# Second norm and its modulation on VectorE in two instructions, with the row kept in plain order until it is scaled

## The diff under test

VectorE now subtracts the mean and multiplies by the modulation's scale in one instruction, ahead of the scan of tile g+4, and multiplies by the inverse deviation and adds the shift in a second one, between the scans and the quotient. ScalarE's activation, GpSimd's multiply and add, and GpSimd's computation of the offset go. The modulation rows and the normalised row stay in plain order; the pair order is made where the row is multiplied by the inverse block scales, which now writes to `scaled_row`, the first 512 columns of `tq`. The roundings of the hidden halves, which had used `tq` for their intermediate, now write it in place, and the row's writes it to `hx`.

```diff
@@ quantise
-                by = to_pairs(raw) if pairs else plain(raw)
+                by = to_pairs(raw) if pairs and not plain_raw else plain(raw)
                 ins = nc.vector.tensor_reduce(a.rearrange("p (g i) -> p g i", i=2), by, AX.X, ALU.max, apply_absolute_value=True)
...
+            elif k == 4 and plain_raw:
+                ins = nc.vector.tensor_tensor(to_pairs(src), plain(raw), plain_scale(r), ALU.mult)
             elif k == 4:
                 ins = nc.vector.tensor_tensor(cols(src), cols(raw), spread(r), ALU.mult)
...
+        scaled_row = tq[:, 0:H]
@@ norm_factors
+        def inverse_deviation(eng, st, s, done):
             nc.gpsimd.tensor_scalar(st[:, 8:9], st[:, 7:8], EPS, None, ALU.add).then_inc(s, 1)
             eng.wait_ge(s, reg(eng, done(1)))
             nc.gpsimd.tensor_tensor(st[:, 9:10], st[:, 8:9], mhalf[:, :], ALU.pow).then_inc(s, 1)
+
+        def norm_factors(eng, st, s, done):
+            inverse_deviation(eng, st, s, done)
             eng.wait_ge(s, reg(eng, done(2)))
             nc.gpsimd.tensor_scalar(st[:, 11:12], st[:, 6:7], st[:, 9:10], -1.0, ALU.mult, ALU.mult).then_inc(s, 1)
@@ set-up of the modulation rows
-                if m in (3, 4):
-                    row, src = to_pairs(row), plain(src)
@@ GpSimd
-                            pool.wait_ge(o_s, nth(pool, o_s, later(n2, -1)))
-                        norm_factors(pool, st2, o_p, lambda k: count(o_p, n2, k))
+                            pool.wait_ge(aff_v, nth(pool, aff_v, later(n2, -1)))
+                        inverse_deviation(pool, st2, o_p, lambda k: count(o_p, n2, k))
...
-                    if runs(n2):
-
-                        if runs(p4):
-                            pool.wait_ge(wkv_v, nth(pool, wkv_v, p4, 9))
-                        pool.wait_ge(o_s, nth(pool, o_s, n2))
-                        nc.gpsimd.tensor_tensor(hx[:, :], hx[:, :], tab[:, 2, :], ALU.mult).then_inc(aff_p, 1)
-                        pool.wait_ge(aff_p, nth(pool, aff_p, n2, 1))
-                        nc.gpsimd.tensor_tensor(hx[:, :], hx[:, :], tab[:, 3, :], ALU.add).then_inc(aff_p, 1)
@@ ScalarE
-                        square(sqx[:, :], hx[:, :]).then_inc(xq_s, 1)
+                        square(sqx[:, :], scaled_row).then_inc(xq_s, 1)
...
-                    if runs(n2):
-
-                        if runs(n):
-                            act.wait_ge(xq_v, nth(act, xq_v, n, 6))
-                        act.wait_ge(o_p, nth(act, o_p, n2))
-                        nc.scalar.activation(to_pairs(hx[:, :]),
-                                             plain(x2[:, n2[1] % 4, :]), ACT.Identity,
-                                             scale=st2[:, 9:10], bias=st2[:, 11:12]).then_inc(o_s, 1)
@@ VectorE
                         quantise(dve, k, h2[:, 0, :], h2[:, 0, :], sq, NBH, 0, h2l[:, 0, 0, :], h2l[:, 1, 0, :],
-                                 hq_v, lambda k: count(hq_v, g, k), pairs=True, inv_ps=ps_inv[0], ...
+                                 hq_v, lambda k: count(hq_v, g, k), tmp=h2[:, 0, :], pairs=True, inv_ps=ps_inv[0], ...
...
-                        quantise(dve, k, hx[:, :], hx[:, :], sqx, NB, 2, hxl[:, 0, :], hxl[:, 1, :],
-                                 xq_v, lambda k: count(xq_v, n, k), pairs=True, inv_ps=ps_inv[2], ...
+                        quantise(dve, k, scaled_row, hx[:, :], sqx, NB, 2, hxl[:, 0, :], hxl[:, 1, :],
+                                 xq_v, lambda k: count(xq_v, n, k), tmp=hx[:, :], pairs=True, plain_raw=True, inv_ps=ps_inv[2], ...
...
                     if runs(n) and not ends(g):
                         finish_row()
+                    if runs(n2):
+
+                        if runs(n):
+                            dve.wait_ge(xq_v, nth(dve, xq_v, n, 6))
+                        dve.wait_ge(o_v, nth(dve, o_v, n2))
+                        nc.vector.scalar_tensor_tensor(hx[:, :], x2[:, n2[1] % 4, :], st2[:, 6:7], tab[:, 2, :],
+                                                       ALU.subtract, ALU.mult).then_inc(aff_v, 1)
                     if runs(p4):
                         wkv_product(p4)
                         for k in range(2):
                             for u in range(2):
                                 wkv_scan(p4, k, u)
+                    if runs(n2):
+                        dve.wait_ge(o_p, nth(dve, o_p, n2))
+                        dve.wait_ge(aff_v, nth(dve, aff_v, n2, 1))
+                        nc.vector.scalar_tensor_tensor(hx[:, :], hx[:, :], st2[:, 9:10], tab[:, 3, :],
+                                                       ALU.mult, ALU.add).then_inc(aff_v, 1)
+                    if runs(p4):
                         wkv_quotient(p4)
```

More of the change, by code:

```diff
@@ L144, in rwkv_swiglu_kernel @@
         rwh_s, rwl_p = sem("rwh_s"), sem("rwl_p")
-        o_t, o_v, o_p, o_s = sem("o_t"), sem("o_v"), sem("o_p"), sem("o_s")
+        o_t, o_v, o_p = sem("o_t"), sem("o_v"), sem("o_p")
         bias_p = sem("bias_p")
-        aff_p = sem("aff_p")
+        aff_v = sem("aff_v")
         xq_v, xq_s, xq_p = sem("xq_v"), sem("xq_s"), sem("xq_p")
@@ L158, in rwkv_swiglu_kernel @@
                kvr_t: 3, exp_s: 2, cin_p: 2, cout_p: 2, wkv_v: 12, rwh_s: 1, rwl_p: 1,
-               o_t: 1, o_v: 4, o_p: 3, o_s: 1, aff_p: 2, bias_p: 1, xq_v: 8, xq_s: 1, xq_p: 3, xt_in: 16,
+               o_t: 1, o_v: 4, o_p: 2, aff_v: 2, bias_p: 1, xq_v: 8, xq_s: 1, xq_p: 3, xt_in: 16,
                gu_t: 4, sg_s: 4, h2_v: 4, hq_v: 16, hq_s: 2, hq_p: 6, ht_in[0]: 32, ht_in[1]: 32, dn_t: 1, fin_v: 1, fin_p: 1}
@@ L346, in paired_scale, with quantise @@
             return v.rearrange("p (g i) -> p g i", i=2).unsqueeze(2).to_broadcast([P, v.shape[1] // 2, BLOCK, 2])
-        def quantise(eng, k, src, raw, sq, nb, slot, hi, lo, s, done, tmp=None, grid=None, ready=None, pairs=False, inv_ps=None):
+        def quantise(eng, k, src, raw, sq, nb, slot, hi, lo, s, done, tmp=None, grid=None, ready=None, pairs=False, inv_ps=None, plain_raw=False):
             n = nb * BLOCK
@@ L428, in aggregate @@
             nc.vector.bn_aggr(st[:, 6:8], st[:, 0:6]).then_inc(s, 1)
-        def norm_factors(eng, st, s, done):
+        def inverse_deviation(eng, st, s, done):
             nc.gpsimd.tensor_scalar(st[:, 8:9], st[:, 7:8], EPS, None, ALU.add).then_inc(s, 1)
@@ L811, in step @@
                             sp.wait_ge(bias_p, nth(sp, bias_p, n))
-                            sp.wait_ge(aff_p, nth(sp, aff_p, n))
+                            sp.wait_ge(aff_v, nth(sp, aff_v, n))
                         sp.dma_start(tab[:, 0:4, :], mod_of(t + (j + 2) // SEQ)[:, 0:4, :].to_broadcast([P, 4, H])
@@ L1064, in q0 @@
                         quantise(dve, k, h2[:, 0, :], h2[:, 0, :], sq, NBH, 0, h2l[:, 0, 0, :], h2l[:, 1, 0, :],
-                                 hq_v, lambda k: count(hq_v, g, k), pairs=True, inv_ps=ps_inv[0], ready=lambda: dve.wait_ge(hq_p, nth(dve, hq_p, g, 3)))
+                                 hq_v, lambda k: count(hq_v, g, k), tmp=h2[:, 0, :], pairs=True, inv_ps=ps_inv[0], ready=lambda: dve.wait_ge(hq_p, nth(dve, hq_p, g, 3)))
                     def q1(k):
                         quantise(dve, k, h2[:, 1, :], h2[:, 1, :], sq, NBH, 1, h2l[:, 0, 1, :], h2l[:, 1, 1, :],
-                                 hq_v, lambda k: count(hq_v, g, 8 + k), pairs=True, inv_ps=ps_inv[1], ready=lambda: dve.wait_ge(hq_p, nth(dve, hq_p, g, 6)))
+                                 hq_v, lambda k: count(hq_v, g, 8 + k), tmp=h2[:, 1, :], pairs=True, inv_ps=ps_inv[1], ready=lambda: dve.wait_ge(hq_p, nth(dve, hq_p, g, 6)))
                     def qx(k):
-                        quantise(dve, k, hx[:, :], hx[:, :], sqx, NB, 2, hxl[:, 0, :], hxl[:, 1, :],
-                                 xq_v, lambda k: count(xq_v, n, k), pairs=True, inv_ps=ps_inv[2], ready=lambda: dve.wait_ge(xq_p, nth(dve, xq_p, n)))
+                        quantise(dve, k, scaled_row, hx[:, :], sqx, NB, 2, hxl[:, 0, :], hxl[:, 1, :],
+                                 xq_v, lambda k: count(xq_v, n, k), tmp=hx[:, :], pairs=True, plain_raw=True, inv_ps=ps_inv[2], ready=lambda: dve.wait_ge(xq_p, nth(dve, xq_p, n)))
                     def finish_row():
@@ L1115, in step @@
                     if runs(n):
-                        dve.wait_ge(aff_p, nth(dve, aff_p, n))
+                        dve.wait_ge(aff_v, nth(dve, aff_v, n))
                         if runs(n5):
```

## What the kernel has to compute

```python
def _layernorm(x, axis=-1, eps=1e-05):
    m = jnp.mean(x, axis=axis, keepdims=True)
    v = jnp.var(x, axis=axis, keepdims=True)
    return (x - m) / jnp.sqrt(v + eps)
...
    def fp4_quant_dequant(x):                     # blocks of 16 along the row
        xb = x.reshape(shape[:-1] + (shape[-1] // BLOCK, BLOCK))
        scale = jnp.max(jnp.abs(xb), axis=-1, keepdims=True) / 6.0
        scale = jnp.maximum(scale, jnp.float32(1e-12))
        xn = xb / scale
        idx = jnp.searchsorted(_MID, jnp.abs(xn))
        q = _GRID[idx] * jnp.sign(xn) * scale
        return q.reshape(shape)
...
    h = _layernorm(x, axis=-1) * (1 + ca) + sa
    x = x + ga * attn(h)                          # k, v, r projections, scan over time, Wo
    h = _layernorm(x, axis=-1) * (1 + cb) + sb
    x = x + gb * ffn(h)                           # silu(gate) * up, then down, all FP4-rounded
```

## Baseline

| | |
|---|---|
| time, median of 3 | 2270.93 us (2267.63 to 2271.45) |
| profiled execution | 2268.67 us, span 2266.9 us |
| PE busy | 2145.0 us, 95% of the span |
| DVE busy | 2077.6 us, 92% |
| ACT busy | 1338.2 us, 59% |
| POOL busy | 1246.6 us, 55% |
| chain that ended last | PE 85%, DVE 6%, issue 3%, ACT 3%, POOL 2%, DMA 1% |

### Its profile

How to read it: one execution, slowest core, us unless ns; L and a number is a source line. 1 busy time by engine, 2 the same in 40 slices (tenths; PEclk the granted TensorE clock), 3 DMA queues, 4 the chain that set the end, 5 groups by cost and what they waited for, 6 DMA issues and landing times.

```text
span 2266.9 us, 51035 instructions
## 1 busy us (share of the span) xinstructions
PE 2145.0 (95%) x14272; PEld 1400.7 (62%) x14272; DVE 2077.6 (92%) x3238; ACT 1338.2 (59%) x2800; POOL 1246.6 (55%) x1805
## 2 busy tenths in 40 slices
PE   4546999999999999999999999999999999999997
PEld 2334666666666666666666666666666666666654
DVE  7878999999999999999999999999999999999885
ACT  5866656665666566656665666566656665666311
POOL 5525566555655655565556655565656556555431
PEclk8667999999999999999999999999999999999999
DMA  7310222232222222321222222222222222222222
GB/s 230 115 52 24 59 50 52 77 69 51 52 77 64 55 51 61 83 55 48 63 64 69 57 60 64 69 56 61 64 50 69 65 65 48 70 66 59 45 56 47
DMA packets 302456, 146.89 MB, mean 65 GB/s; under 512 B 266928, under 2 KB 266928, under 8 KB 301112
## 3 DMA queue, kind: packets, MB, share of 16 engines
q1 hardware_dynamic: 295200, 143.01, 25.5%
q10 hardware_dynamic: 6944, 0.29, 0.2%
HBM read 63.47 MB, written 16.86 MB: 35 GB/s over the span
## 4 chain that ended last, share of the span: by engine, by line
PE 85%; DVE 6%; issue 3%; ACT 3%; POOL 2%; DMA 1%; DVEq 0%; SPq 0%; POOLq 0%; ACTq 0%
PE bank L1261 58%; PE bank L1376 19%; PE bank L1277 7%; PE bank L281 1%; ACT w_gu L582 1%; POOL h2l L569 1%; ACT before L304 1%; DVE amax L362 1%; DVE tq L370 0%; ACT mixed L304 0%; POOL mixed L872 0%; DVE nq L372 0%; DVE amax L402 0%; DMA tab<-in_L_ffn_w_up_dram 0%; DVE h L1205 0%
## 5 line engine op out<-in xcount | busy, mean ns | idle before, releaser
L1261 PE MATMUL bank<-w_gu,xT 128*128 128x352 f16 x5952 | 900.4, 313 | 13.4 <-DMA xT<-hxl 10.7
L1261 PEld LDWEIGHTS bank<-w_gu,xT 128*128 128x128 f16 x5952 | 582.0, 98 | 330.3 <-DMA xT<-hxl 11.1
L1261 PE MATMUL bank<-mixed,w_pr 128*128 128x256 f16 x4608 | 517.9, 274 | 14.7 <-POOL mixed L872 14.7
L1261 PEld LDWEIGHTS bank<-mixed,w_pr 128*128 128x128 f16 x4608 | 452.8, 98 | 82.8 <-issue 15.4
L1376 PE MATMUL bank<-w_dn,h2T 128*128 128x512 f16 x2112 | 468.6, 380 | 6.1 <-DMA h2T<-h2l 6.0
L1376 PEld LDWEIGHTS bank<-w_dn,h2T 128*128 128x128 f16 x2112 | 206.5, 98 | 244.0 <-DMA h2T<-h2l 9.1
L432 POOL TENSOR_SCALAR st<-st 128x1 f32<-128x1 f32 x128 | 118.1, 923 | 307.0 <-DVE st L428 303.7
L304 ACT ACTIVATE before<-bank,a_before 128x128 f32<-128x128 f32 x768 | 275.7, 482 | 16.4 <-ACT before L297 12.8
L304 ACT ACTIVATE mixed<-bank,a_now 128x128 f32<-128x128 f32 x768 | 278.9, 548 | 0.0
L382 ACT ACTIVATE sq<-h 128x704 bf16<-128x704 f32 x128 | 100.8, 788 | 300.9 <-DVE h L368 300.7
L969 ACT ACTIVATE sg<-bank 128x352 f32<-128x352 f32 x256 | 118.3, 463 | 267.8 <-PE bank L1261 266.8
(11 more groups left out here) (117 smaller groups left out, 3128.3 us busy)
## 6 DMA issues: line engine op xcount, KB each, us to landing
xa<-in_L_attn_x_dram SPq DMA_DIRECT2D x64, 256.0 KB, 2.7
x<-in_L_attn_x_dram SPq DMA_DIRECT2D x64, 256.0 KB, 2.9
out_dram<-x SPq DMA_DIRECT2D x64, 256.0 KB, 2.1
tab<-mod_dram SPq DMA_DIRECT2D x8, 1024.0 KB, 4.4
w_dn<-in_L_wmod_dram SPq DMA_DIRECT2D x4, 1024.0 KB, 7.3
h2T<-h2l SPq DMA_TRANSPOSE x256, 2.8
tab<-in_L_ffn_w_gate_dram SPq DMA_DIRECT2D x11, 256.0 KB, 2.9
tab<-in_L_ffn_w_up_dram SPq DMA_DIRECT2D x11, 256.0 KB, 3.5
```

The costliest lines, as they stand in the source:

```text
L1261: last = nc.tensor.matmul(out, left[k][a], right[k][b], start=(k == 0 and i == 0), stop=(k == n - 1 and i == 2))
```

## On the chip

The kernel now needs 3.5% more time.

The changed kernel takes 2349.77 us (median of 4, 2348.08 to 2351.59) beside 2269.64 us for the kernel before (2267.63 to 2271.45): a ratio of 1.0354, 95% interval 1.0341 to 1.0366. It is 80 us slower. The direction and the engine were forecast; the time lies 20 us above the forecast 2330 us and 4 us above the top of the range.

What follows compares the result with a forecast made beforehand. VectorE would bound the loop: eight steps 8 x 33.10 + 2.5 = 267.3 us, 8.2 us more; seven turns give 57 us, steps outside the loop 2 us; 2271 + 59 = 2330 us, range 2308 to 2346 us.

Steps and rivals of the forecast that it cites:

- What bounds the loop: Middle of the kernel: VectorE, at 31.85 us a tile against TensorE's 32.33 us, would need 33.10 us and bound the loop.
- What the pair costs: VectorE's two added instructions over 512 float32 elements: 1.25 us together, from similar ones at 0.66 and 0.61 us; neither waits.
- the gap at a jump: VectorE starts late after each jump of the loop, by 2.5 us of "issue", counted once per eight steps.
- The slack: VectorE in the loop: about 1.8 us to spare in eight steps (257.3 against 259.1 us), some 0.2 us in one.
- the GpSimd and ScalarE work which goes had been slowing VectorE: Rival: removed instructions had slowed VectorE's own by 1.2 us a step; time stays 2271 us; no change 0.03.
- the plain order, the strided write of the scaled row or the in-place intermediates cost time: Prediction's claim: the plain order of the row and the swapped buffers should alter no duration.

## Review

### Why the forecast had the direction right and the size too small

**What bounds the loop: right.** The prediction held that VectorE, with only a fraction of a microsecond to spare in a step of 32.33 us, would become the bounding engine once it had two more instructions over 512 float32 elements. Its step went from 31.85 us to 33.17 us, and TensorE, which had waited 2.0 us for VectorE's gated product between 400 and 2200 us, waited 49.2 us for it. With the two instructions cut to one column the kernel took 2288.4 us instead of 2349.8 us: 61 of the 80 us are the pair's elements. These elements, which every step of the engine that now bounds the loop has to pay, are the main cause of the loss.

**What the pair costs: slightly small.** The prediction took 1.25 us for both, from two neighbours that moved the next start by 0.66 and 0.61 us. It called both the same kind of instruction, but the second is a plain tensor_tensor. The new two moved it by 0.66 and 0.64 us, and the step grew by 1.32 us. Some steps were 0.2 us longer still (33.36 us). With the gap at the loop's jumps restored to its old length by satisfied waits ahead of the loop, the kernel takes 2334.5 us, 67 us above the one before, where the forecast had 59 us for just this. That difference alone would have stayed within the range, whose top was 2346 us.

**The step that failed: the gap at a jump.** The prediction carried 2.5 us per turn of the loop over from the trace before, as if it were a constant of the jump. It was 4.6 to 5.2 us in the changed kernel, 28.7 us over six jumps in place of 16.0 us, and neither the sum nor the range had anything for it; about 15 of the 20 us that the forecast missed are this. The 15 instructions that the change adds to VectorE's stream ahead of the loop put the loop's start three instructions ahead of a boundary at which the sequencer waited a second time, 2.1 to 2.5 us. With the loop moved on by 16 places the gap was 2.5 to 2.7 us again and the time 15.3 us lower; with it moved by three places the one run took 2336.9 us; with two places the second gap stood two instructions earlier and the one run still took 2347.9 us. The kernel before, moved to the same bad place, lost 18 us with none of the change in it.

The second wait is a fetch of instructions. At each of the changed kernel's six jumps the DMA queue that carries VectorE's instructions moved 8192 bytes in the second gap, which ended 1.2 to 1.4 us behind that transfer; the boundary itself returns every 128 instructions. The Trainium skill, Runtime: NRT & Kernel Launch, Instruction fetch mechanics, says that an engine's instructions are fetched in blocks of 16 KiB, 256 instructions, and that a taken branch out of the two blocks held waits for its target's block. The trace agrees on the wait behind the branch, 2.8 to 3.1 us with one such transfer in it. It does not agree on the size, which is 8192 bytes and 128 instructions for VectorE here, and the measurement decides. The second wait, for the block behind the target's, is what these runs add. The same section of the Trainium skill calls the crossing of a boundary mostly hidden. Inside a turn of the loop the trace agrees, with about 0.35 us at a boundary; just behind a jump it was not hidden. Why the transfer of the next block starts only 0.6 to 0.9 us behind the loop's first instruction, in every kernel here, the runs do not show.

**The slack was counted wrongly, which changed little here.** The prediction took the difference between 259.1 us and 257.3 us in eight steps as time to spare. It isn't a store. In the kernel before with the longer gap, TensorE stood still at each jump, up to 2.6 us, and VectorE only afterwards went faster than TensorE; eight steps took 261.4 to 263.1 us where the sum of VectorE's own steps and the gap was 260. In the changed kernel VectorE never catches up, so its own steps and gaps do add.

**The ways in which it could have come out otherwise.** That the GpSimd and ScalarE work which goes had been slowing VectorE: with that work gone and the pair cut to one column, the time was 2288.4 us, 3 us above the kernel before with its loop in the same place (2285.1 us), and VectorE's step was 0.26 us longer than before, of which the two short instructions make 0.24 us. VectorE's mixing instruction did fall from 1902 to 1781 ns on average, but the 31.85 us that the forecast began from already had it at the shorter length. That the plain order, the strided write of the scaled row or the in-place intermediates cost time: with these alone the kernel took 2267.4 us beside 2267.2 us.

**The account.** From the kernel before: order and buffers 0 us; the loop in the bad place 18 us; the pair's instructions at one column 3 us; their elements 61 us. Together 82 us, measured 80 us (the kernel before took 2269.6 us beside the changed kernel and 2267.2 us beside the others). The parts depend on their order: the bad place is 18 us in the kernel before and 15 us in the changed one, and the 3 us are about the spread of single runs.

### What to carry to other kernels

Where two engines both fill a step, compare each one's own length, read where it is behind and waits for nothing, with the pace of the other; an instruction moved to the fuller one is paid in every step, however idle the engine is that it came from. A gap behind a loop's jump is not a constant: look at the sequencer's records and the instruction queue's packets behind it, and if the loop begins just ahead of a boundary of the fetched blocks, a few satisfied waits ahead of it move it off (here three instructions gave 11 to 13 us back, in one run, and sixteen 13 to 15 us). A change that only adds instructions ahead of a loop can cost as much as work in it, so measure it with the loop's start held in place before judging the work.

### What the runs showed of the hardware that I had not expected

- A jump of VectorE's loop cost 2.5 to 2.8 us, or 4.6 to 5.2 us when the loop began one or three instructions ahead of the boundary, with nothing between. The block behind the target's could be used 2.3 to 2.6 us behind the loop's first instruction. In the kernel before the boundary lay 18 instructions behind the loop's start, and no second gap was seen there: those instructions take about 2.9 us (1322.83 to 1325.7 us), longer than that.
- VectorE's stream was fetched in transfers of 8192 bytes, one every 128 instructions. The other instruction queue moved 127 transfers of 16,384 bytes (2.08 MB), and in a turn of the loop they come about every 256 of TensorE's records.
- TensorE's clock fell behind long waits. In the changed kernel TensorE had stood still for 5.5 us at one jump; then it was granted 0.57 of its full speed, that is mostly 1.2 instead of 2.4 GHz, for about 7 us. Windows of the changed kernel, TensorE alone (window us, length, busy us, granted clock, DMA share, GB/s), behind the jump and after it:

```profile
1101.20:1108.20 7.00, 7.00 (x28) 0.57 0.00 0
...
1108.20:1115.00 6.80, 6.80 (x45) 1.00 0.18 37
```

  28 matmuls in the first stretch, 45 in the second. As VectorE bounds the loop, this cost only part of a microsecond in the step: 33.87 us behind that jump against 33.17 us.
- A scalar_tensor_tensor over one column took 0.20 to 0.22 us, over 512 columns 0.73 to 0.75 us: about 0.53 us is for the elements, the rest is fixed. Dropping the elements saved 1.06 us of 1.32 us in a step.
